# Softmax attention in a two-layer decoder kernel: values and sums of a unit in one set of products, split by DMA, and another order on TensorE

## The chip, the cores and the metric

One core of one Trainium2 chip. The metric is the time of one execution in microseconds (us), taken on the device; the median of several executions counts. A profiled execution of the same program gives the trace.

## The reference

Eight sequences of 128 tokens with 128 features pass through two pre-norm layers. Cut to what matters here:

```python
x = x + L0_attn(norm(x))            # gated linear recurrence, scan over tokens
x = x + L0_xattn(norm(x), ctx)      # 16 heads of 8, rotary, softmax      ("cross")
x = x + L0_ffn(norm(x))             # 16 experts top-4 and two shared
x = x + L1_attn(norm(x))            # two softmax attentions: over all tokens ("long"),
                                    # and within learned segments ("segment"),
                                    # both projected, joined and projected again
x = x + L1_xattn(norm(x), ctx, m)   # softmax attention with a given mask ("given")
x = x + L1_ffn(norm(x))             # 8 experts top-2

def attention(q, k, v):             # the core of each of the four, 16 heads
    s = einsum('bhqd,bhkd->bhqk', q, k) / sqrt(8)     # masked in two of them
    return einsum('bhqk,bhkd->bhqd', softmax(s), v)
```

## The kernel before, in words

One instruction stream for each engine, written out by hand and joined by semaphores: TensorE (PE), VectorE (DVE), ScalarE (ACT), GpSimd (POOL) and SyncE (SP, which issues the loads). An engine takes its instructions in the order in which they are written.

**Units and stages.** Sequences are handled in pairs; a `Pair` is one attention over two sequences, and each of its two sequences is a unit `n` (`s` is 0 or 1). `attention_b` runs the four cross pairs, `attention_de` four long and four segment pairs in turn and then four given pairs: 16 pairs, 32 units. Both are pipelines of stages: `stage(r, p, q, ..)` makes the inputs of pair `r`, the scores and maxima of pair `p` (one behind) and the end of pair `q` (two behind); `late` is a segment pair three behind, whose projection with its long pair is finished then. Each engine has its own `stage` with its own order.

**One unit.** PE projects the inputs (`inputs`); POOL splits queries and keys into a high and a low half-precision part (`split_high`, `split_low`); PE transposes them (`stack_T`) and ACT copies that into `qkT`. `scores` multiplies, with queries on the partitions, eight heads at a time into `sc[0]` and eight into `sc[1]` (`half`). DVE takes the maxima over keys (`maxima`, L1391) and after the second half writes them, split in two, into spare columns of the query stack (L1398, L1400). PE transposes that again (`stack_maxima`, L895), ACT copies it (`stacks_m`), and `scores_T` makes the scores once more with keys on the partitions and the maximum already subtracted, in the same two PSUM pairs of banks. ACT takes the exponential into `probs` (`exp`, L624).

`numerators` (L912) then multiplies the values into the exponentials, 16 products of 128 columns, one for each head group, into `AV`; `sums` (L919) does the same with `ones_pad` into `SUMS`, so that each row of features meets its own head's sum on the same partition. In the code PE puts `numerators` ahead of the wait for the maxima (`u_m`), and `sums` behind the transposes. `normalise` on DVE takes the reciprocal of `SUMS` (L1406) and multiplies `AV` by it; both read PSUM. The output projection (`outputs`, `late_projections`, `late_transposes`, `late_fusion`) follows.

**Order in a stage before.** PE: scores(p,0,0), scores_T(q,1,1), stack_T(p,1), transposes of r's inputs, late transposes, scores_T(q,1,0), scores(p,0,1), inputs(r,0), numerators(q,1), maxima of (p,0), sums(q,1), late fusion, scores(p,1,0), scores_T(p,0,1), stack_T(r,0), scores_T(p,0,0), scores(p,1,1), inputs(r,1), projections of q, numerators(p,0), maxima of (p,1), sums(p,0). DVE: maxima(p,0,0), normalise(q,0), maxima(p,0,1), the rest of the first half, maxima(p,1,0), additions of late, normalise(q,1), maxima(p,1,1), the rest. A score set waits until the exponential or the maximum that read its banks last has gone by. `keep_busy` gives PE products of 512 columns that nobody reads, at the start and the end of a pipeline.

## Time and profile before

| | |
|---|---|
| median of 3 runs | 485.23 us (483.99 to 487.8) |
| profiled execution | 485.42 us, its span 483.6 us |
| PE busy | 427.8 us, 88% of the span |
| DVE busy | 361.4 us, 75% |
| ACT busy | 269.8 us, 56% |
| POOL busy | 163.6 us, 34% |
| mean granted clock of TensorE | 0.965 of full speed |

The span runs from the first to the last instruction. Busy time is the time in which an engine has an instruction under way; products on PE overlap. The granted clock is a share of full speed (1.0 is 2.4 GHz, 0.5 is 1.2 GHz). In groups of instructions, "idle before" is the idle time of the engine just ahead of them, with what ended it. In the chain and in timelines `xN` counts merged instructions, weight loads included in the chain; an f32 product is two instructions.

### The profile page before, as it was taken

The numbers are of one execution on the slowest core, as the hardware profiler recorded it, in microseconds if no ns is written. First come the engines' busy times: TensorE is split into PE (matmuls) and PEld (weight loads), VectorE is DVE, ScalarE is ACT, GpSimd is POOL, SyncE is SP. The second block draws the span as 40 slices with busy tenths as digits, with TensorE's granted clock in tenths as the row PEclk, the third lists the DMA queues.
The fourth block names the chain that finished last, engine by engine and source line by source line (L and its number), as shares of the span: only waits on it lengthen the run. The fifth ranks groups of instructions, "written<-read, shape, count | busy, mean of one in ns | idle before, by whom it ended". The sixth has DMA issues, their size and how long they took to land.

```text
span 483.6 us, 14168 instructions
## 1 busy us (share of the span) xinstructions
PE 427.8 (88%) x5669; PEld 279.1 (58%) x5669; DVE 361.4 (75%) x906; ACT 269.8 (56%) x399; POOL 163.6 (34%) x297
## 2 busy tenths in 40 slices
PE   8997888898679999878887987789989999999996
PEld 3554665665346666446565655545554556777775
DVE  3766477678898888657868688467666785999995
ACT  2513555552746777266656666335455577777763
POOL 6113323302458877442424324122334011211110
PEclk9899699899999999979999999699999999999999
DMA  8000000000011141000000000000000001121101
GB/s 273 2 2 11 13 19 18 20 3 0 16 35 50 49 112 67 2 1 3 2 3 3 3 1 3 1 23 3 24 3 1 3 3 43 54 78 47 44 1 45
DMA packets 9082, 13.10 MB, mean 27 GB/s; under 512 B 1466, under 2 KB 7490, under 8 KB 9026
## 3 DMA queue, kind: packets, MB, share of 16 engines
q1 hardware_dynamic: 8884, 12.25, 8.3%
q8 instruction: 41, 0.67, 0.6%
q14 instruction: 13, 0.11, 0.1%
q10 hardware_dynamic: 144, 0.07, 0.1%
HBM read 11.79 MB, written 0.52 MB: 25 GB/s over the span
## 4 chain that ended last, share of the span: by engine, by line
PE 61%; DVE 26%; ACT 4%; issue 4%; POOL 3%; DMA 1%; DVEq 0%; POOLq 0%; ACTq 0%
DVE smax L1391 10%; PE bk L919 5%; PE sc L861 4%; PE bk L912 3%; PE bk L1242 3%; PE bk L1232 3%; PE bk L1234 3%; DVE inv_sum L1406 3%; PE sc L1092 3%; PE sc L1094 3%; PE sc L1093 3%; PE bk L895 2%; PE bk L963 2%; DVE gated L1733 2%; PE bk L786 2%
## 5 line engine op out<-in xcount | busy, mean ns | idle before, releaser
L1391 DVE TENSOR_REDUCE smax<-sc 128x8 f32<-128x1024 f32 x64 | 78.1, 1220 | 60.2 <-PE sc L861 60.2
L624 ACT ACTIVATE probs<-sc 128x1024 f32<-128x1024 f32 x64 | 65.2, 1025 | 58.8 <-PE sc L861 58.6
L1721 DVE SCALAR_TENSOR_TENSOR x_all<-bk,comb,x_all 128x128 f32<-128x128 f32 x192 | 53.7, 342 | 1.4 <-PE bk L1242 1.3
L545 POOL TENSOR_TENSOR gated_lo<-gated,gated_hi 128x512 f16<-128x512 f32 x36 | 41.7, 1160 | 27.7 <-ACT gated_hi L705 26.4
L740 ACT ACTIVATE probs<-sc,w 128x512 f32<-128x512 f32 x64 | 40.8, 686 | 15.5 <-PE sc L1094 15.4
L912 PE MATMUL bk<-probs,v_pad 128*32 128x128 f32 x1024 | 37.1, 289 | 4.2 <-issue 2.9
L1799 DVE TENSOR_TENSOR p_lo<-probs,p_hi 128x1024 f16<-128x1024 f32 x32 | 38.4, 1223 | 2.9 <-ACT p_hi L747 2.4
L452 POOL TENSOR_TENSOR w_lo<-w,w_hi 128x1024 f16<-128x1024 f32 x8 | 18.0, 2250 | 60.1 <-ACT w_hi L620 60.1
L861 PE MATMUL sc<-qmT,qkT 32*128 32x128 f16 x512 | 26.1, 221 | 13.4 <-DVE smax L1391 12.7
L643 ACT ACTIVATE qmT<-bk 128x512 f16<-128x512 f16 x32 | 19.1, 597 | 32.9 <-PE bk L895 32.9
L919 PE MATMUL bk<-probs,ones_pad 128*32 128x128 f32 x1024 | 37.1, 289 | 0.0
L639 ACT ACTIVATE qkT<-bk 128x1024 f16<-128x1024 f16 x32 | 32.6, 1020 | 7.9 <-PE bk L840 7.9
L705 ACT ACTIVATE gated_hi<-gated 128x512 f16<-128x512 f32 x36 | 22.6, 630 | 25.0 <-DVE gated L1733 24.9
L1191 PE MATMUL bk<-w_hi,gated_hi 128*128 128x128 f16 x144 | 26.0, 219 | 9.8 <-issue 3.8
L912 PEld LDWEIGHTS bk<-probs,v_pad 128*32 128x32 f32 x1024 | 28.0, 115 | 10.9 <-issue 9.3
L1406 DVE RECIPROCAL inv_sum<-bk 128x128 f32<-128x128 f32 x32 | 30.4, 949 | 1.8 <-PE bk L919 1.8
L489 POOL CAST q_stack<-qkv 128x256 f16<-128x256 f32 x16 | 6.4, 402 | 72.4 <-PE bk L895 32.1
L919 PEld LDWEIGHTS bk<-probs,ones_pad 128*32 128x32 f32 x1024 | 28.1, 116 | 3.9 <-issue 1.0
L1232 PE MATMUL bk<-w_hi,p_hi 128*128 128x128 f16 x256 | 30.3, 219 | 0.0
L1234 PE MATMUL bk<-w_lo,p_hi 128*128 128x128 f16 x256 | 30.3, 219 | 0.0
L861 PEld LDWEIGHTS sc<-qmT,qkT 32*128 32x128 f16 x512 | 15.4, 94 | 25.2 <-issue 24.2
L861 PE MATMUL sc<-qkT 24*128 24x128 f16 (+1 forms) x512 | 26.3, 221 | 0.6 <-ACT probs L624 0.6
(256 smaller groups left out, 1070.5 us busy)
## 6 DMA issues: line engine op xcount, KB each, us to landing
w<-in_w SPq DMA_DIRECT2D x8, 514.0 KB, 4.0
w<-in_w SPq DMA_DIRECT2D x18, 192.0 KB, 2.3
wd<-in_wd SPq DMA_DIRECT2D x1, 644.0 KB
x_all<-in_x SPq DMA_DIRECT2D x2, 256.0 KB, 3.5
ctxT<-in_ctx_t SPq DMA_DIRECT2D x4, 128.0 KB, 2.9
ctx_tok<-in_ctx SPq DMA_DIRECT2D x4, 128.0 KB, 2.1
mask_in<-in_mask SPq DMA_DIRECT2D x4, 128.0 KB, 2.5
out<-x_all SPq DMA_DIRECT2D x1, 512.0 KB, 3.2
```

Source lines behind the costliest of these rows:

```text
L545: pool.tensor_tensor(gated_lo[:, k % DEPTH, :], gated[:, k % DEPTH, :], gated_hi[:, k % DEPTH, :], ALU.subtract).then_inc(c_glo, 1)
L624: act.activation(probs[:, n % 2, half, :], sc[half][:, :], ACT.Exp, scale=HD ** -0.5).then_inc(u_exp, 1)
L740: act.activation(hid[:, k % 2, fc, :], (bank_a, bank_b, bank_c, bank_d)[fc], ACT.Gelu, bias=w1[:, k // 2, 1024 + fc:1025 + fc]).then_inc(f ...
L861: mm = pe.matmul(sc[half][:, jj * 512 + g * 128:jj * 512 + (g + 1) * 128], stationary(r, g), moving(r, g), start=not mask, stop=True, skip ...
L912: pe.matmul(AV[32 * g:32 * g + 32, :], v_pad[:, s, g, 32 * i:32 * i + 32], probs[:, s, i // 2, c], start=i == J - 1, stop=i == 0)
L919: mm = pe.matmul(SUMS[32 * g:32 * g + 32, :], ones_pad[:, 32 * i:32 * i + 32], probs[:, s, i // 2, c], start=i == J - 1, stop=i == 0)
L1232: pe.matmul(dst, hid_hi[:, h, fc, t], w1_hi[:, slot, c], start=b == 0 and fc == 0, stop=False, skip_group_check=True)
L1234: pe.matmul(dst, hid_hi[:, h, fc, t], w1_lo[:, slot, c], start=False, stop=False, skip_group_check=True)
L1391: dve.tensor_reduce(smax[:, s, 8 * half:8 * half + 8], sc[half][:, :].rearrange("p (h k) -> p h k", k=S), X, ALU.max).then_inc(u_max, 1)
L1406: dve.reciprocal(inv_sum[:, s, :], SUMS).then_inc(u_rsum, 1)
L1721: op = dve.scalar_tensor_tensor(x_all[:, bb, :], (bk4, bk5)[k % 2][:, b * 128:(b + 1) * 128], w, x_all[:, bb, :], ALU.mult, ALU.add)
L1799: dve.tensor_tensor(hid_lo[:, k % 2, fc, :], hid[:, k % 2, fc, :], hid_hi[:, k % 2, fc, :], ALU.subtract).then_inc(f_lo, 1)
```

## The change

*One set of products.* `v_pad` now holds, for each group and half, 16 columns a head pair: values in the even ones, a 1 in the odd ones. `weigh` (8 products for each half, 16 a unit) gives values and sums together, on alternating partitions, into `WEIGHTED`, 256 columns. `numerators`, `sums` and `ones_pad` go.

*Copy and DMA.* ACT copies `WEIGHTED` into `weighted_sb` (`weighted_out`); SP moves it with two DMAs within SBUF into `num_sum`, which puts values and sums of a feature on the same partition (`move_weighted`). `normalise` waits for those and reads SBUF. Features come out in another order, so that the rows of the output weights are reordered beforehand, and the addition of a given pair is two instructions with a permuted pattern in place of one.

*Order on PE.* scores(p,0,0) goes to the end of the stage before, scores(p,1,0) right behind the maxima of (p,0), scores(p,1,1) ahead of scores_T(p,0,0); half of `weigh` stands where `numerators` stood and half behind those scores; the projections are taken apart by unit and moved, late transposes and fusion go to the stage's second half. `qkT` has three buffers.

*Unread products.* `stack_maxima` issues four products of 256 columns ahead of its wait for `u_m`, wherever another stack follows.

*DVE.* normalise(q,0) and the short rows go behind both maxima of (p,0), normalise(q,1) and the additions of `late` behind both of (p,1). `lone` and `lone_x` have two buffers. ACT's order follows.

```diff
+            def move_weighted(n):
+                s = n % 2
+                sp.wait_ge(u_avs, n + 1)
+                if n >= 2:
+                    sp.wait_ge(u_norm, n - 1)
+                for half in range(2):
+                    sp.dma_start(num_sum[64 * half:64 * half + 64, s, :, :], weighted_sb[:, s, half, :])\
+                      .then_inc(u_moved[s], 16)
...
+            def weighted_out(n, s):
+                act.wait_ge(u_av, n + 1)
+                if n >= 2:
+                    act.wait_ge(u_moved[s], 32 * (n // 2))
+                act.activation(weighted_sb[:, s, :, :], WEIGHTED.rearrange("p (h q) -> p h q", h=2), ACT.Copy)\
+                   .then_inc(u_avs, 1)
...
             def stack_maxima(p, s, following):
                 n, q_all = p.n + s, stacks_of(p)[0]
-                pe.wait_ge(u_m, n + 1)
                 if following:
                     pe.wait_ge(u_qkT, n + 2)
+                    for _ in range(4):
+                        pe.matmul(bk7[:, 256:512].rearrange("p (g q) -> p g q", g=2), ident_h[:, :],
+                                  ident_h[:, :].unsqueeze(1).to_broadcast([128, 2, S]), start=True, stop=True)
+                pe.wait_ge(u_m, n + 1)
...
+            def weigh(n, s, half, r):
+                if half == 1:
+                    pe.wait_ge(u_vpad, n + 1)
+                    if n >= 1:
+                        pe.wait_ge(u_avs, n)
+                    if r and r.kind == "cross":
+                        pe.wait_ge(v_sb, r.n + 2 - s)
+                pe.wait_ge(u_exp, 2 * n + 2 - half)
+                for jj in range(2):
+                    for g in range(G):
+                        c = slice((jj * G + g) * 128, (jj * G + g + 1) * 128)
+                        mm = pe.matmul(WEIGHTED[32 * g:32 * g + 32, 128 * half:128 * half + 128],
+                                       v_pad[:, s, 2 * g + half, 32 * jj:32 * jj + 32], probs[:, s, half, c],
+                                       start=jj == 0, stop=jj == 1)
...
+                if late:
+                    late_transposes(late)
+                if q and q.kind == "segment":
+                    late_projection(q, r, 0)
+                elif q and q.kind == "cross" and not last:
+                    output(q, 0)
                 if p:
+                    scores(p, 1, 1)
                     scores_T(p, 0, 0, True)
-                    scores(p, 1, 1)
                 if r:
                     inputs(r, 1, q)
...
-                    numerators(p.n, 0, r)
-                    stack_maxima(p, 1, r)
-                    sums(p.n, 0)
+                if p:
+                    weigh(p.n, 0, 1, r)
+                    stack_maxima(p, 1, r)
+                if r:
+                    scores(r, 0, 0)
+                if p:
+                    weigh(p.n, 0, 0, r)
+                if late:
+                    late_fusion(late, r)
...
             def normalise(q, s):
                 n = q.n + s
-                dve.wait_ge(u_av, n + 1)
-                dve.reciprocal(inv_sum[:, s, :], SUMS).then_inc(u_rsum, 1)
+                dve.wait_ge(u_moved[s], 32 * (n // 2) + 32)
+                dve.reciprocal(inv_sum[:, s, :], num_sum[:, s, 1, :]).then_inc(u_rsum, 1)
```

## Rows read from the trace of the kernel before

**Rows 1.** The windows view of two neighbouring stages: stretch, length, busy time by engine, clock, DMA

```profile
238.00:251.20 13.20, 12.40 (x237) 8.74 (x237) 8.53 (x19) 7.89 (x12) 3.73 (x10) 1.00 0.01 3
251.20:265.00 13.80, 10.52 (x240) 7.74 (x240) 12.35 (x29) 8.91 (x11) 5.49 (x16) 1.00 0.01 2
```

**Rows 2.** The chain that ended last: start us, length us, what

```profile
65.56 1.24 DVE smax L1391
...
80.72 1.24 DVE smax L1391
...
257.74 1.13 DVE smax L1391
258.88 0.88 DVE inv_sum L1406
...
262.22 1.01 PE bk L919 x32
...
285.14 1.13 DVE smax L1391
...
344.25 1.24 DVE smax L1391
...
359.85 1.24 DVE smax L1391
```

**Rows 3.** Groups of 238 to 292.4 us: busy, mean ns, idle before and releaser

```profile
L1391 DVE TENSOR_REDUCE smax<-sc 128x8 f32<-128x1024 f32 x16 | 19.5, 1218 | 9.2 <-PE sc L861 9.2
L624 ACT ACTIVATE probs<-sc 128x1024 f32<-128x1024 f32 x16 | 16.4, 1024 | 15.3 <-PE sc L861 15.3
...
L643 ACT ACTIVATE qmT<-bk 128x512 f16<-128x512 f16 x8 | 4.8, 597 | 4.9 <-PE bk L895 4.9
```

**Rows 4.** The timeline of ACT: a copy of 128x256 out of PSUM

```profile
244.70 0.38 ACT L580 ACTIVATE xnT<-bk 128x256 f32<-128x256 f32 x1
```

**Rows 5.** The DMA view (KB each, us to landing) and SP's timeline

```profile
ident<-in_ident ACTq DMA_DIRECT2D x1, 64.0 KB, 2.5
...
decay_in<-in_decay SPq DMA_DIRECT2D x1, 1.0 KB, 4.8
...
324.53 0.43 SPq L384 DMA_DIRECT2D mask_in<-in_mask  x1
```

**Rows 6.** The timeline of PE: start us, length us, line, what, idle before

```profile
249.20 0.23 PE L786 MATMUL bk<-bias,ones_h 2*128 2x128 f16 x1
...
250.79 0.23 PE L861 MATMUL sc<-qkT 30*128 30x128 f16 x2
...
253.13 0.91 PE L982 MATMUL bk<-wd,xnT 128*128 128x384 f32 x2
253.88 0.51 PE L990 MATMUL bk<-wd,xnT 128*128 128x8 f32 x4
...
255.66 0.40 PE L895 MATMUL bk<-ident_h,q_seg 128*128 128x128 f16 x4 [0.27 <-DVE q_seg L1400]
255.99 1.08 PE L919 MATMUL bk<-probs,ones_pad 128*32 128x128 f32 x32
...
257.36 0.40 PE L838 MATMUL bk<-ident_h,q_stack 128*128 128x128 f16 x4
257.59 0.39 PE L840 MATMUL bk<-ident_h,k_stack 128*128 128x128 f16 x4
```

**Rows 7.** The timeline of PE: four unread products of 512 columns

```profile
372.01 1.04 PE L938 MATMUL bk<-ident_h 128*128 128x512 f16 x4
```

**Rows 8.** The timeline of DVE: the first of the segment codes

```profile
255.48 0.17 DVE L1432 TENSOR_REDUCE seg_m<-bk 128x2 f32<-128x16 f32 x1
```

**Rows 9.** The timeline of DVE: a reciprocal in the last drain

```profile
384.01 0.96 DVE L1406 RECIPROCAL inv_sum<-bk 128x128 f32<-128x128 f32 x1 [0.29 <-PE bk L919]
```

**Rows 10.** The windows view at the hand-over to the given pairs

```profile
301.00:303.00 2.00, 0.79 (x31) 0.52 (x20) 1.89 (x4) 1.14 (x2) 1.56 (x4) 0.94 0.00 0
303.00:305.00 2.00, 1.99 (x32) 1.69 (x36) 0.00 (x0) 0.60 (x1) 0.00 (x0) 0.50 0.00 0
```

More of the change, by code:

```diff
@@ L389, in _ @@
                 sp.dma_start(w1[:, e, :], A["w1"][e]).then_inc(ld_w1[e], 16)
+            for n in range(UNITS_D, given(0).n):
+                move_weighted(n)
             for i in range(2, B // 2):
@@ L393, in _ @@
                 load_pair(i)
+                for n in range(given(i - 2).n, given(i - 1).n):
+                    move_weighted(n)
+            for n in range(given(B // 2 - 2).n, given(B // 2 - 1).n + 2):
+                move_weighted(n)
             with sp.Fori(1, E1 // 2) as p:
@@ L436, in _ @@
             pool.tensor_copy(bias_hi[:, :], bias_in[:, :]).then_inc(made, 1)
-            pool.memset(v_pad[:, :, :, :], 0.0)
-            pool.memset(ones_pad[:, :], 0.0).then_inc(ready, 1)
+            pool.memset(v_pad[:, :, :, :], 0.0).then_inc(ready, 1)
             pool.wait_ge(ready, 3)
-            pool.memset(own(ones_pad[:, :]), 1.0)
+            for s in range(2):
+                pool.memset(own(s, 1), 1.0)
             pool.memset(k_stack[:, :, :].rearrange("p s (h c) -> p s h c", c=SLOT)[:, :, :, 24:26], MAX_SCALE)\
@@ L654, in stage @@
                     values_in(r, 0)
+                if r and r.kind in ("long", "segment"):
+                    inputs(r, 0)
+                if p:
+                    stacks_m(p.n, 0)
+                if q:
+                    weighted_out(q.n + 1, 1)
+                if p:
+                    exp(p.n, 1)
                 if late:
@@ L658, in stage @@
                        .then_inc(d_shT, 1)
+                if r and p:
+                    stacks(r.n, 0)
                 if p:
-                    stacks(p.n + 1, 1)
-                if r and r.kind in ("long", "segment"):
-                    inputs(r, 0)
-                if p:
-                    stacks_m(p.n, 0)
-                    exp(p.n, 1)
                     exp(p.n, 0)
@@ L674, in stage @@
                         inputs(r, 1)
-                if q and q.kind == "segment":
-                    act.wait_ge(d_short_ps, q.i + 1)
-                    act.activation(longT[:, :, :].rearrange("p s t -> p (s t)"), bk4[:, 0:256], ACT.Identity,
-                                   bias=lt_bo[:, 0:1]).then_inc(d_long, 1)
                 if p:
@@ L877, in scores @@
                     pe.wait_ge(u_exp, 2 * n - 1)
-                heads(p, s, half, rows, lambda r, g: qkT[r, s, g, :], lambda r, g: qkT[r, s, 4 + g, :],
+                heads(p, s, half, rows, lambda r, g: qkT[r, n % 3, g, :], lambda r, g: qkT[r, n % 3, 4 + g, :],
                       False).then_inc(u_s, 1)
@@ L1110, in stage @@
                     keep_busy(bank_d, 2)
-                if late:
-                    late_transposes(late)
+                if p:
+                    scores(p, 0, 1)
                 if q:
@@ L1499, in outputs @@
                     dve.wait_ge(given_ps, q.i + 1)
-                    dve.tensor_tensor(both(q.i), at, both(q.i), ALU.add).then_inc(x_end, 1)
+                    for s in range(2):
+                        xs = x_all[:, 2 * q.i + s, :].rearrange("p (g h c) -> p h g c", g=G, h=2)
+                        op = dve.tensor_tensor(xs, at[:, s, :].rearrange("p (h g c) -> p h g c", g=G, h=2), xs, ALU.add)
+                    op.then_inc(x_end, 1)
                 elif q.kind == "segment":
@@ L1661, in stage @@
                     maxima(p, 1, 0)
-                if late:
-                    outputs(late)
                 if last == LN_C:
                     route_scores(0)
+                if p:
+                    maxima(p, 1, 1)
+                if r and r.kind == "given":
+                    inputs_given(r, q)
+                if r and r.kind == "cross":
+                    rotate(r, 1)
+                if r and r.kind == "long":
+                    inputs_segment(segment(r.i))
                 if q:
@@ L1671, in stage @@
                     route1_weights(0)
-                if p:
-                    maxima(p, 1, 1)
                 if ahead:
                     norm_apply(0, 4, ahead, at=4)
-                if r and r.kind == "given":
-                    inputs_given(r)
+                if late:
+                    outputs(late)
                 if nxt and nxt.kind == "given":
```

190 lines of the change are left out of this document (93 added, 97 removed).

## Prediction

> **What bounds the kernel now.** I read the totals first: TensorE (PE) is busy 88% of the span and VectorE (DVE) 75%, but the busy share of a stage says little, so I went on to the stages by windows, then to the chain that ended last, then to single instructions. The change touches only the softmax attention: four cross pairs (about 36 to 109 us) and twelve pairs of the second layer (about 195 to 387 us). In two neighbouring stages PE is busy 12.40 of 13.2 us and 10.52 of 13.8, DVE 8.53 and 12.35 [rows 1]: neither engine is full in both. The chain shows why: it goes DVE, PE, DVE within every unit. A reduce of the first half's maxima, then the reciprocal of the unit two behind (0.88), the second reduce, the transposes of the maxima, then the 16 sums matmuls (1.01), which nobody on the chain needs, and only then the scores for which the next reduce waits [rows 2]. So two things stand on the path that needn't: the reciprocal between two reduces, and the sums between the transposes and the next scores. The groups say the same: 16 reduces had 9.2 us of idle time before them, all ended by the scores on PE [rows 3].
>
> Stage lengths, from reduces of the same place: a long and a segment stage together 27.4 us (257.74 to 285.14), a cross stage 15.2 (65.56 to 80.72), a given stage 15.6 (344.25 to 359.85) [rows 2].
>
> **The change, part by part.** *One pass.* Values and sums come from one set of 16 matmuls (two halves of 8) where there were 32. A set takes 1.01 us [rows 2], so PE loses 1.0 us in each of 32 units, 32 us in all: that is the gain if all of it lay on the path.
>
> *The copy and the DMA.* ScalarE (ACT) now copies 128x256 out of PSUM, as it does for xnT in 0.38 [rows 4]. ACT is then at about 9.5 of a 12.3 us stage; in a long stage its exponentials (1.02) and copies put the copy of the transposed maxima some 0.7 us later than PE would. Two DMAs of 64 KB within SBUF follow. The trace has none inside SBUF; the nearest is 64 KB from HBM, 2.5 us from issue to landing, and an issue holds SP 0.43 [rows 5]. I take 3.0 us from the end of the copy to the landing of the second; the far end is the 4.8 us of the slowest small transfer [rows 5], the near end I put at 1.5. DVE waits for the landing in order, so its reduces stand behind it. Where does it reach that wait? The normalisation of the first unit now stands behind both reduces and the split of maxima, about 2.2 us after the exponential that opens the stage has ended; the copy of that unit ended 1.3 to 2.0 us before that exponential's end. That leaves 3.5 to 4.2 us: hidden at 3.0, with 0.5 to spare. The second unit has over 4. SP itself does nothing else there, except that context and mask loads and the loads of expert weights now queue behind the moves; those weights are wanted tens of us after the last move, so I take nothing.
>
> *The order.* The scores of the next unit go ahead of the transposes' wait or straight behind it, and qkT has a third buffer for that. I follow one half-stage (one unit) from the end of an exponential E. Floor, by the durations of [rows 2, 3, 6]: scores 0.2 and 0.2 until DVE has them, reduce 1.22 and split 0.5, transposes 0.4, ACT copy 0.6, transposed scores 0.35, exponential 1.02 and some 0.4 of hand-overs: 4.9 us. On top comes what PE has queued ahead of the transposes: in a segment stage scores 0.2, transposed scores 0.2, inputs 1.0 (0.75 for the product [rows 6] and its bias), counts 0.2, half of the weighing 0.5, the unread products 0.45. Four of 512 columns took 1.04 as a group [rows 7], so four of 256 are taken at 0.45 to 0.5; they begin only when PE comes to them, so they fill a wait in part and add the rest. PE is ready for the transposes 2.6 us after E, DVE's maxima at 2.2: PE is 0.4 late.
>
> Written out, first and second half: a long stage 5.6 (ACT is late) and 7.0, where fusing the finished segment pair (1.59 from 249.20 to 250.79 [rows 6]) now stands at the stage's end; a segment stage 5.2 and 5.7. Behind the second half DVE must do the segment codes (2.26 from 255.48 to 257.74 [rows 2, 8]), a normalisation 1.25, an addition 0.4 and the next first reduce: 0.2 late in the long stage, 0.5 in the segment one (normalisation, lone rows, layer norm). Sum 24.2, and 0.4 for what follows on tiles: 24.6 against 27.4, so 1.4 a stage. Six full stages: -8.4, and -0.5 for the first.
>
> Cross, by the same steps (rotation 1.25 on DVE, splitting 1.7 on POOL, both beside PE's inputs; PE must still wait 0.6 for the copy of the values): 6.5 and 6.9 against 15.2, 1.8 a stage; two full stages and two at half: -5. Given: every set of scores has a mask product in front, a half is 6.7 and 7.1, but DVE (two reduces, masks, statistics, two additions in place of one) is about 1.1 late: 14.9 against 15.6 here, more in the stage before it, and the stage where segments hand over to given pairs runs in part at the low clock (below). Five stages: -8 (between -4 and -14).
>
> *The drains.* After each layer's last pair nothing covers copy and DMA: 0.4 + 3.0, less the sums (1.0) and 0.2 of wait: +2.2, twice, +4.4. The reciprocal that followed the sums at once at 384.01 [rows 9] waits for the landing instead, and the first norm of the feed-forward part waits for it.
>
> *Edits with one answer:* reordered weight rows come from the host, mix_rep lies on qkT long before that is used, the second buffer of lone and the added waits (on scores that PE issued a half-stage earlier) cost nothing, since DVE meets them with the work done; were that wrong, DVE's masks would wait up to one reduce, 1.2.
>
> *Tiles.* Four transposes followed by four others take 0.23 until the next begin (257.36 to 257.59); followed by the 32-column sums, 0.33 (255.66 to 255.99) [rows 6]: 0.1 for the change of shape. The new order has one more such change in a unit, 3 us in all if on the path, of which I took about half above. The Trainium skill has a rule that speaks against the order: TensorEngine Tiling, Key Properties, says that changing the tiling mode drains TensorE. It gives no price; the 0.1 agrees with it, and with all changes on the path the time would be 2 us above mine.
>
> **Sum.** -8.9 - 5 - 8 + 4.4 = -17.5. The profiled execution took 485.42 us (span 483.6 and 1.8 around it), 0.2 over the median of 485.23. 485.4 - 17.5 is about 468.
>
> **Rivals.** *More gain:* all the sums were on the path and DVE, freed of its waits, stays full: 32 saved, 4.4 given back, and a few us less at the low clock: 455. For it: 9.2 us of idle DVE in two pairs of stages [rows 3]. Against: PE's own queue, above. *Little gain:* PE stays late by the unread products (0.45 x 30 = 13 us) and the in-order DVE eats the rest: 478. For it: PE at 12.40 of 13.2 [rows 1]. *The DMA is late:* at 4.8 us in place of 3.0 DVE stands 1.3 us at each first normalisation, 14 stages, 18 us: 486, no change; it decides from 3.5 us. *The low clock, slower:* where PE had been busy 0.79 of 2 us, at the hand-over to the given pairs, its granted clock (0.94 in that stretch) was 0.50 in the next, half of full speed, thus 1.2 GHz [rows 10]. With half of the weighing gone and PE still waiting for DVE, such falls may come in ordinary stages. A stage's 9 to 11 us of PE work then takes about twice as long, some 8 us more. Two such stages eat the gain, four give 468 + 32 = 500. Against: the share of PE work in a stage stays about 0.75 to 0.95 by my schedule, and the unread products fill part of the waits. That the change doesn't do what it says is the second rival: the sums gone, but replaced on PE by unread work.
>
> **How the numbers follow.** Forecast 468 with a chance of 0.50 (its own range 461 to 475); more gain 0.20; little gain 0.12; late DMA 0.07; low clock 0.11. The range that leaves out no more than 2 in 10 goes from 453, below the second case, to 482. A measurement can tell 1%, about 4.9 us, from no change. Faster by more: 0.50 + 0.20 + most of the little gain, 0.79; within 1%: 0.09; slower: 0.12.
>
> **What the profile after would show.** Right: the sums' group gone and the weighing at half of the two groups' time; reduces with less than half the idle time before them; a long and a segment stage together near 24.6; reciprocals that wait for DMA only in the two drains; 2 us more between a layer's last weighing and the next norm. Wrong: reciprocals that wait for the DMA in every stage (landing over 3.5 us); a granted clock of 0.5 in stages where it was 1.0; PE idle before the transposes, which would mean that the unread products cost nothing and DVE alone decides.

## The result and the profile after

The changed kernel took 481.8 us (median of 4, 475.05 to 487.6) beside 484.81 us for the one before on the same chip (483.99 to 487.8). The ratio is 0.985, with a 95% interval of 0.980 to 0.989; a second set of four executions gave 485.91 beside 485.0, ratio 0.991 (0.982 to 1.000). These ratios leave out the two longest of each four executions, in which TensorE's clock was low (0.931 to 0.945); that the changed kernel has such executions is part of its cost, told below. So the gain is 4 to 7 us at best, and near nothing by the medians. 17.5 were forecast.

The profiled execution of the changed kernel took 484.09 us (span 482.3, mean granted clock 0.943; before 0.965). As the clock is 1.0 or 0.5, the time at the low clock is 2 x span x (1 - mean clock): 55 us here, 34 before. That is the first sign of where the gain went.

First what went as forecast. The windows view of two neighbouring full stages, first reduce to first reduce (stretch, length, busy time by engine, clock, DMA): the two of the kernel before, then the same two of the changed one ([rows 1] is cut at other places):

```profile
243.68:257.66 13.98, 12.08 (x246) 8.91 (x247) 10.06 (x22) 8.56 (x13) 3.86 (x11) 1.00 0.01 3
257.66:270.72 13.06, 10.88 (x232) 7.61 (x230) 10.85 (x27) 8.23 (x11) 5.36 (x16) 1.00 0.01 3
```

```profile
247.19:259.81 12.62, 11.76 (x181) 7.98 (x179) 10.98 (x25) 8.90 (x16) 4.72 (x14) 1.00 0.09 27
259.81:271.81 12.00, 11.34 (x185) 7.62 (x183) 10.46 (x26) 9.11 (x13) 4.77 (x12) 1.00 0.07 19
```

Together 24.62 us, where 24.6 was forecast; before it was 27.04 here and 27.4 one stage further on. TensorE (PE) is busy 93 and 94% of them, 86 and 83% before. A part of the chain of waits in that stretch (start, length, what), against [rows 2]:

```profile
248.55 0.40 PE sc L899 x8
248.95 0.14 PE bk L824
249.10 0.84 PE bk L1017 x2
249.94 0.57 PE bk L952 x16
250.51 0.54 PE bk L932 x4
251.06 0.22 PE bk L936 x4
251.28 0.33 PE sc L899 x8
251.61 0.62 PE bk L952 x16
```

Before, the chain went from DVE to PE and back in every unit. Now most of it stays on PE: scores, inputs, half of the weighing (L952), the unread products (L932), the transposes of the maxima (L936), scores, the other half. Of the chain's pieces in these two stages PE has 15.9 us, DVE 5.8 (most of it at the end of the second) and ACT 2.4; before, PE had 8.2 and DVE 17.4. The groups of 238 to 292.4 us (busy, mean ns | idle before, releaser), against [rows 3], say the same from the other side:

```profile
L1442 DVE TENSOR_REDUCE smax<-sc 128x8 f32<-128x1024 f32 x18 | 21.9, 1219 | 7.6 <-PE sc L899 7.6
L647 ACT ACTIVATE probs<-sc 128x1024 f32<-128x1024 f32 x18 | 18.5, 1029 | 4.3 <-PE sc L899 4.0
```

The exponentials' idle time fell from 15.3 to 4.3 us. The reduces still wait 0.42 us each (0.58 before), so "less than half", named as a sign, did not come. Over the whole run, by groups and by the DMA view:

```profile
L952 PE MATMUL bk<-probs,v_pad 128*32 128x128 f32 x1024 | 45.7, 303 | 3.2 <-ACT qkv L653 2.7 <-issue 0.5
...
L1457 DVE RECIPROCAL inv_sum<-num_sum 128x128 f32<-128x128 f32 x32 | 30.3, 946 | 8.7 <-DMA num_sum<-weighted_sb 8.6
...
L673 ACT ACTIVATE weighted_sb<-bk 128x256 f32<-128x256 f32 x32 | 12.3, 385 | 16.9 <-PE bk L952 16.9
```

```profile
num_sum<-weighted_sb SPq DMA_DIRECT2D x64, 64.0 KB, 2.1
```

The copy costs 0.385 us (0.38 taken). A DMA takes 2.1 us from its issue to its landing, that is, until the waiting engine may go on; the landing of the second comes 2.75 us behind the end of the copy, where 3.0 was taken. The reciprocals wait for the DMA 8.6 us in all, in two places only, the drains. The first is this (timeline; idle time and its releaser in brackets):

```profile
104.46 0.95 DVE L1457 RECIPROCAL inv_sum<-num_sum 128x128 f32<-128x128 f32 x1 [4.47 <-DMA num_sum<-weighted_sb]
105.73 0.68 DVE L1573 TENSOR_TENSOR xT_lo<-xnT_all,xT_hi 128x512 f16<-128x512 f32 x1
...
106.48 0.39 PE L1119 MATMUL sc<-xT_hi,w_hi 128*128 128x512 f16 x1 [2.50 <-DVE xT_lo L1573]
```

VectorE (DVE) sits 4.47 us at the head of its stage; behind it stands the low part of the experts' input, and PE waits 2.50 us for that. Then the clock falls, as the windows show:

```profile
104.00:106.00 2.00, 0.00 (x0) 0.00 (x0) 1.43 (x3) 0.38 (x1) 0.00 (x0) 1.00 0.11 33
106.00:108.00 2.00, 1.52 (x6) 0.55 (x6) 1.57 (x6) 1.40 (x2) 0.00 (x0) 0.81 0.53 135
108.00:110.00 2.00, 2.00 (x8) 1.11 (x7) 1.77 (x6) 0.74 (x2) 0.00 (x0) 0.50 0.57 193
```

The other falls are of the kind of [rows 10], but in more places: 48 to 66 us (cross), 213 to 219 and 233 to 240 (filling of the second layer), 297 to 305 and 316 to 321 (hand-over to the given pairs), 384 to 387 (second drain). The kernel before had falls at 47 to 57, 91 to 95, 211 to 217, 303 to 310 and 313 to 316 us. Here is one in the changed kernel:

```profile
231.00:233.00 2.00, 1.34 (x28) 0.93 (x24) 1.97 (x4) 1.86 (x3) 1.26 (x5) 1.00 0.13 38
233.00:235.00 2.00, 1.24 (x11) 0.85 (x11) 1.95 (x3) 0.97 (x2) 0.00 (x0) 0.63 0.14 40
235.00:237.00 2.00, 2.00 (x20) 1.00 (x19) 0.87 (x4) 0.93 (x2) 0.10 (x1) 0.50 0.00 0
```

and the same stretch of a later run (the one with the drains' order changed, whose instructions are the same up to the end of this stretch but for the first drain):

```profile
231.00:233.00 2.00, 1.34 (x36) 0.90 (x24) 1.93 (x5) 1.67 (x3) 1.24 (x5) 1.00 0.05 13
233.00:235.00 2.00, 1.24 (x19) 0.71 (x14) 1.97 (x3) 1.18 (x2) 0.02 (x1) 1.00 0.22 65
235.00:237.00 2.00, 2.00 (x40) 1.34 (x38) 1.90 (x7) 1.16 (x3) 0.93 (x3) 1.00 0.00 0
```

PE is equally busy in both, 1.34 and 1.24 of 2 us, with the same two pauses (0.66 us for an exponential, 0.76 for a reduce). In one the clock falls to half, in the other it stays. The eight executions of the changed kernel differ by up to 13.7 us, and their time follows the clock. The two extremes give a price: 475.05 us (span 473.3, clock 0.969, 29 us low) and 488.74 (487.0, 0.931, 67 us low), so 13.7 us for 38, or 0.36 us for each us at the low clock (0.35 by a line through all eight).

### The profile page after: what moved, and what is told of

Same layout as the page of the kernel before. It is cut to its first block, busy times and chain, and to the rows that moved or that the text cites. A ratio compares the mean times of both kernels' runs of the same rounds, so it can differ in the third digit from the quotient of the medians.

```text
span 482.3 us, 12495 instructions
## 1 busy us (share of the span) xinstructions
PE 428.6 (89%) x4765; PEld 268.3 (56%) x4765; DVE 363.8 (75%) x910; ACT 279.9 (58%) x431; POOL 165.3 (34%) x297
## 4 chain that ended last, share of the span: by engine, by line
PE 63%; DVE 20%; ACT 8%; issue 4%; POOL 2%; DMA 2%; SPq 0%; DVEq 0%; POOLq 0%; ACTq 0%
PE bk L952 6%; PE sc L899 6%; DVE smax L1442 4%; ACT probs L647 3%; PE bk L1293 3%; PE bk L1283 3%; PE bk L1285 3%; PE sc L1133 3%; PE sc L1135 3%; PE sc L1134 3%; PE bk L932 3%; PE bk L1017 2%; PE bk L998 2%; PE bk L824 2%; DVE gated L1788 2%
## 5 line engine op out<-in xcount | busy, mean ns | idle before, releaser
L952 PE MATMUL bk<-probs,v_pad 128*32 128x128 f32 x1024 | 45.7, 303 | 3.2 <-ACT qkv L653 2.7
L743 ACT ACTIVATE gated_hi<-gated 128x512 f16<-128x512 f32 x36 | 22.7, 630 | 24.7 <-DVE gated L1788 24.6
L1457 DVE RECIPROCAL inv_sum<-num_sum 128x128 f32<-128x128 f32 x32 | 30.3, 946 | 8.7 <-DMA num_sum<-weighted_sb 8.6
L952 PEld LDWEIGHTS bk<-probs,v_pad 128*32 128x32 f32 x1024 | 26.8, 117 | 15.1 <-issue 10.7
L899 PEld LDWEIGHTS sc<-qkT 24*128 24x128 f16 (+1 forms) x512 | 15.8, 96 | 22.6 <-issue 19.4
L439 POOL TENSOR_SCALAR ln_var<-mv 128x2 f32<-128x2 f32 (+1 forms) x18 | 4.5, 250 | 67.0 <-DVE mv L1343 66.8
L1133 PE MATMUL sc<-xT_hi,w_hi 128*128 128x512 f16 x64 | 24.8, 387 | 2.0 <-DVE xT_lo L1573 2.0
```

What stands on the lines that cost most here:

```text
L899: mm = pe.matmul(sc[half][:, jj * 512 + g * 128:jj * 512 + (g + 1) * 128], stationary(r, g), moving(r, g), start=not mask, stop=True, skip ...
L952: mm = pe.matmul(WEIGHTED[32 * g:32 * g + 32, 128 * half:128 * half + 128], v_pad[:, s, 2 * g + half, 32 * jj:32 * jj + 32], probs[:, s, h ...
L1133: pe.matmul(bank, w1_hi[:, slot, c], xT_hi[:, t], start=True, stop=False)
```

## The experiments

Theory: the schedule gave what was forecast in the full stages, and pauses of PE at filling, hand-over and drains took it back through the low clock. Rivals: the unread products fill PE's queue; the removed sums had not been on the path; the landing is late. All edits are to the changed kernel, but for before_hold, which edits the kernel before. The runs were taken on five chips, the kernel before beside each (medians 484.55 to 485.17). Times are medians; "low" is the time at the low clock in the profiled execution.

| run | us (n) | ratio to before (95%) | span, clock, low |
|---|---|---|---|
| after_again | 485.91 (4) | 0.991 (0.982 to 1.000) | 487.0, 0.931, 67 |
| no_unread | 498.42 (4) | 1.029 (1.022 to 1.035) | 495.3, 0.891, 108 |
| drain_fix | 479.84 (4) | 0.987 (0.981 to 0.993) | 478.4, 0.957, 41 |
| weigh_twice | 494.27 (4) | 1.019 (1.013 to 1.024) | 495.0, 0.972, 28 |
| hold | 471.94 (4) | 0.977 (0.973 to 0.981) | 468.0, 0.986, 13 |
| hold_drain | 472.49 (4) | 0.977 (0.973 to 0.981) | 467.4, 0.990, 9 |
| cross_values | 477.18 (4) | 0.988 (0.983 to 0.993) | 472.3, 0.969, 29 |
| order_back | 483.18 (10) | 0.997 (0.994 to 1.000) | 480.2, 0.955, 43 |
| best | 469.33 (6) | 0.967 (0.964 to 0.971) | 467.4, 0.985, 14 |
| unread_twice | 478.22 (4) | 0.989 (0.984 to 0.993) | 475.8, 0.989, 10 |
| slow_move | 492.58 (4) | none | 488.4, 0.963, 36 |
| before_hold | 478.02 (4) | 0.986 (0.982 to 0.990) | 476.8, 0.989, 10 |
| hold_part | 468.41 (4) | 0.966 (0.963 to 0.969) | 468.7, 0.985, 14 |
| best_part | 466.62 (6) | 0.965 (0.962 to 0.968) | 464.8, 0.987, 12 |
| drain_order | 469.7 (4) | 0.970 (0.966 to 0.975) | 467.8, 0.986, 13 |
| best_order | 467.08 (6) | 0.962 (0.958 to 0.967) | 465.5, 0.985, 14 |

**after_again**: no edit.

> The changed kernel, unaltered, for a second profile. Theory of the clock (the schedule gained what the stages' sum says, and pauses of TensorE at the fill, the hand-over and the two drains then cost some of it at the low clock): executions with a mean granted clock of 0.96 to 0.97 come near 473 to 476 us, those of 0.93 to 0.95 at 481 to 487, some 0.35 us for each us more at the low clock; a long and segment pair takes 24.6 us at either. Rival (the order of the stages itself cost what the sums brought): the time doesn't follow the clock, 480 at any of them.

478.31, 484.28, 487.54 and 488.74 us at clocks of 0.962, 0.942, 0.945 and 0.931: the time follows the clock but for one, and at 0.96 it is 478, some 2 us over the range named. The full stages again took 24.5 us a pair.

**weigh_twice**: each half of the weighing issued twice.

```diff
-                for jj in range(2):
+                for jj in (0, 1, 0, 1):
```

> Each half of the weighing is issued twice with the same result, which puts back on TensorE the instructions of the removed sums and nothing else (16 instructions a unit and half, 1.43 us a unit by the busy time of 45.7 us for 32 units). If TensorE is the bound of the steady stages, these grow by 2.8 us each less what idle time they fill, and the time by 30 to 45 us. If the sums lay beside other work, the time grows by under 10 us.

The second products cost 71.6 - 45.7 = 25.9 us of PE by their group (0.81 a unit), not 1.43 a unit. First reduces of every other stage, in the timeline of DVE:

```profile
249.34 1.21 DVE L1442 TENSOR_REDUCE smax<-sc 128x8 f32<-128x1024 f32 x1
...
277.11 1.21 DVE L1442 TENSOR_REDUCE smax<-sc 128x8 f32<-128x1024 f32 x1
```

A pair takes 27.8 us, 3.2 longer, which is all of 4 x 0.81. So such products are on the path of these stages in the changed kernel; for the kernel before, [rows 2] had the sums on the chain. But the whole run is only 8 to 12 us longer than the changed kernel's two medians: with the products back, the low time is 28 us in place of 55 to 67. At 0.36 us a us the two spans would, by estimate, be 485 and 462.5 without any low clock, 22.5 apart. Products like the removed sums cost PE time and hold the clock.

**no_unread**: the loop of four unread products left out of the split of maxima.

> The four unread products of 256 columns left out, all else as changed. If they take TensorE time that the queue hasn't got (0.45 us in front of the transposes, 31 units, in stages where TensorE is the bound), the time falls by 8 to 14 us and the pair of stages from 24.6 to about 23.8. If they lie in a wait for the maxima, the pair stays at 24.6 and the time within 2 us. If they hold the clock, TensorE runs at the low clock inside the steady stages (granted clock below 0.9 between 218 and 296 us) and the time is 490 or more.

The four products hold the clock, above all in the cross layer: without them it stood at 0.50 from 46 to 108 us, with them it was back at 1.0 from 66 us on. The windows view without them:

```profile
60.00:80.00 20.00, 18.74 (x175) 11.77 (x175) 11.69 (x24) 9.00 (x14) 5.40 (x13) 0.50 0.05 15
```

In the second layer three pairs ran at the full clock. The first, right behind a fall, took 25.0 us; the next two took 23.6 and 24.7, where the changed kernel took 24.6 and 25.6. So at the full clock the four cost some 0.9 to 1.0 us a pair, about half of the 4 x 0.45 that they occupy, and the 498 us are the clock's.

**order_back**: PE's scores at their old places.

```diff
+                if p:
+                    scores(p, 0, 0)
                 if p and not q:
                     keep_busy(bank_d, 7)
...
                 if p:
                     stack_maxima(p, 0, True)
-                    scores(p, 1, 0)
                 if q:
                     weigh(q.n + 1, 1, 0, r)
 
                 if p:
+                    scores(p, 1, 0)
                     scores_T(p, 0, 1, True)
...
-                if r:
-                    scores(r, 0, 0)
```

> One pass, DMA and unread products as changed, but TensorE's scores back at their places of before: the next unit's scores at the head of its stage and behind the second half of the weighing. If the order carries part of the gain, a long and segment pair of stages takes 25.5 to 27 us in place of 24.6 and the time rises by 6 to 14 us. If the sums alone carried it, the pair stays within 0.3 us of 24.6.

At the full clock a pair took 25.3 us (257.81 to 283.07) in place of 24.6, and the next 25.6 with either order. So this order of the scores is worth some 0.6 of the 2.8 us, less than the 25.5 to 27 expected would say, and the time did not rise by the 6 to 14. The rest is the one pass together with what was moved beside it (projections, DVE's order), which no run takes apart. The cross stages took 14.7 and 14.8, as with the new order.

**unread_twice**: eight unread products at each split in place of four, on the kernel with the pauses filled (hold, below).

> The kernel with the pauses filled, and eight unread products in place of four at every split of maxima: the suspected cost doubled while the clock is held. If TensorE's own queue stands in front of the transposes in every stage, each of 31 units pays 0.45 us, the time rises by 10 to 14 us and a long and segment pair goes from 24.5 to 26.3. If the four lie in the wait for the maxima, with 0.4 us or more to spare, the pair stays. Between these, a pair of about 25.4 would say that half of the splits wait for the maxima and half for TensorE.

A pair takes 26.1 to 26.3 us (24.5 with four) and a cross stage 15.6 (14.8 with four): 0.4 us a unit, all of it on the path. So no room is left behind the four, and by no_unread about half of these is on the path too. The rival "PE stays late by the unread products" has this much truth. The time rose by 6.3 us only, not by the 10 to 14 expected: from the last segment pair's first reduce to the last one it took 70.0 us, with four 69.8 (68.3 in hold_drain, whose clock did not fall there), and the clock was somewhat higher (0.981 to 0.993 against 0.976 to 0.986).

**hold**: unread products in the pauses that stand ahead of a fall of the clock.

```diff
-                    for _ in range(4):
+                    for _ in range(11 if p.kind == "given" and p.i == 0 and s == 0 else 4):
...
+                pause = q and p and r and {(1, "segment"): (9, 10), (0, "given"): (9, 16), (1, "given"): (9, 14)}\
+                    .get((r.i, r.kind))
+                if pause:
+                    pe.wait_ge(qkv_sb, min(r.n - UNITS_D, 16))
+                    fill(bk5[:, 384:512], pause[0])
                 if p:
                     scores(p, 0, 1)
+                if pause:
+                    fill(bk5[:, 384:512], pause[1])
...
+                if r and r.kind == "cross" and p and not q:
+                    fill(bk7[:, 256:512], 6)
                 if r:
                     stack_T(r, 0)
...
+                if p and not q:
+                    fill(*((bk4[:, 0:256], 5) if p.kind == "cross" else (bk6[:, 0:256], 12)))
                 if p:
                     scores(p, 1, 1)
```

> Further unread products, only in pauses that the trace of the changed kernel shows ahead of a fall of the clock: in the second stage of each layer (11 of 256 columns in the cross layer, 12 of 256 in the second layer), in the fourth stage of the second layer (19 of 128), and in the two stages of the hand-over to the given pairs (25 and 23 of 128, and 7 of 256). Theory of the clock: TensorE keeps the high clock there, its low stretches shrink from some 55 us to 10 to 20, the drains' two alone, and the time falls by 9 to 13 us against the changed kernel, to 467 to 472. Rival (the falls come from something else, or the products push what follows them back): the low stretches stay, or go and the time stays above 477.

468.0 us of span with 13 us low, 10 to 14 us faster than the changed kernel's two medians. The products are read by nobody, and the full pairs stay at 24.5 us: what they change is the clock. The same place as above, by windows:

```profile
224.00:226.00 2.00, 1.91 (x24) 1.20 (x23) 1.96 (x3) 1.19 (x2) 0.00 (x0) 1.00 0.14 42
```

**before_hold**: the kernel before, filled in its own pauses in the same manner (before the first split of maxima and the scores of each layer's second stage, and in the two stages of the hand-over).

> The kernel before, with unread products in the pauses that its own trace shows ahead of falls of the clock (second stage of each layer, hand-over to the given pairs), and no other edit. If the clock is worth the same there, its 34 us at the low clock shrink to 10 to 15 and the time falls by 6 to 10 us to 475 to 479, some 5 to 9 us above the changed kernel filled likewise; that difference is then what the change is worth at a held clock. If the pauses of before didn't matter, the time stays at 484.

As expected: 478.02, low 34 to 10 us. So at a held clock the change is worth 471.94 - 478.02 = -6.1 us (two chips; by the ratios to the kernel before it is 4.7, by the two profiled executions 8.8). The low clock takes some of that away again: filling gave the kernel before 7 us and the changed one 10 to 14.

**cross_values**: the cross pairs' values in a bank of their own.

```diff
-                act.activation(qkv[:, s, 2 * D:], bk6[:, 384:512], ACT.Copy).then_inc(v_sb, 1)
+                act.activation(qkv[:, s, 2 * D:], bk4[:, 0:128], ACT.Copy).then_inc(v_sb, 1)
...
-                    if r and r.kind == "cross":
-                        pe.wait_ge(v_sb, r.n + 2 - s)
```

> In the cross stages the values go into another PSUM bank than the weighing, so that the weighing needn't wait for ScalarE's copy of the values. If TensorE's own queue bounds the cross stages, as the trace of the changed kernel says (it comes to the transposes of the maxima 1.9 us after VectorE has them), the two waits of 0.63 and 0.78 us leave the path and a cross stage falls from 14.9 to 13.3 to 13.9 us, the time by 3 to 5 us at the same clock. If POOL's splitting of the rows or VectorE bounds them, the stage stays at 14.9.

Behind it stands this of the changed kernel (timeline of a cross stage): DVE has split the maxima at 77.25, and PE comes to the transposes at 79.17, after a wait for the values' copy, half of the weighing and the unread products.

```profile
77.02 0.23 DVE L1451 SCALAR_TENSOR_TENSOR q_stack<-smax,q_stack 128x16 f16<-128x16 f32 x1
...
78.14 0.64 PE L952 MATMUL bk<-probs,v_pad 128*32 128x128 f32 x16 [0.63 <-ACT qkv L653]
...
78.72 0.61 PE L932 MATMUL bk<-ident_h 128*128 128x256 f16 x4
```

With the values elsewhere the waits are gone, and the windows view of that stage shows 13.7 us at the full clock in place of 14.93 (the changed kernel first):

```profile
73.92:88.85 14.93, 12.56 (x185) 8.47 (x186) 10.50 (x21) 8.95 (x15) 4.52 (x12) 1.00 0.06 19
...
68.20:81.90 13.70, 12.39 (x187) 8.38 (x186) 10.61 (x21) 8.94 (x15) 4.55 (x12) 1.00 0.07 21
```

So PE's queue, with these two waits, bounded the cross stages. The run as a whole gained less than the 3 to 5 us expected: at the clock of 0.969 it took 474.07 us, the changed kernel 475.05, and at 0.962 476.55 against 478.31.

The Trainium skill (PSUM — Partial Sum Buffer, section on bank collisions) gives the reason for such a wait: accesses of two engines are to be kept apart by bank (the simple version of its rule), not by address. No run here shows a collision.

**slow_move**: three unread DMAs of 64 KB ahead of each move, on the filled kernel.

```diff
+                for k in range(3):
+                    sp.dma_start(unread_sb[:, k, :], ident[:, :]).then_inc(u_unread, 16)
                 for half in range(2):
```

> The kernel with the pauses filled, and three DMAs of 64 KB that nobody reads ahead of every move of values and sums, so that the landing comes some 1.3 us later (three issues of 0.43). The prediction's step: at 3.0 us there is about half a us to spare at the first normalisation of a stage and more at the second. By it VectorE now waits 0.5 to 1 us at the first normalisation in the long and segment stages, the drains lose 1.3 each, and the time rises by 6 to 14 us. If the landing had far more room, only the drains lose and the time rises by 2 to 4.

The two executions with the higher clock took 486.37 and 490.14 us, 14 to 18 over the filled kernel; by the price above some 8 of it is the clock's (36 us low against 13). The reciprocals' group, first here, then of the filled kernel:

```profile
L1483 DVE RECIPROCAL inv_sum<-num_sum 128x128 f32<-128x128 f32 x32 | 30.4, 949 | 30.1 <-DMA num_sum<-weighted_sb 29.9
```

```profile
L1475 DVE RECIPROCAL inv_sum<-num_sum 128x128 f32<-128x128 f32 x32 | 30.3, 946 | 9.1 <-DMA num_sum<-weighted_sb 9.0
```

The landing came 4.6 us behind the end of the copy, 1.9 later than the 2.75 of the filled kernel, not 1.3. Outside the drains eleven normalisations now waited 0.7 to 2.0 us, and the drains had waits of 6.45, 6.06 and 2.49. The trace of the filled kernel gives the room directly: the tightest normalisations of the long and segment stages begin 3.5 to 3.7 us behind the end of their copy (277.92 to 281.38, for one), so 0.7 to 1.0 behind the landing. The prediction had 3.5 to 4.2, and 0.5 to spare at 3.0; but the tightest are the first unit of a long pair and the second of a segment pair, not the first unit everywhere. At its real time the landing is hidden but for the drains and one wait of 0.64 us in the filling stages.

**drain_fix** and **hold_drain**: in the drains ScalarE (ACT) copies the last unit but one ahead of the experts' input, and DVE normalises it behind the low part and the clamp. The second run adds the filled pauses.

```diff
                 if q:
-                    weighted_out(q.n, 0)
+                    if not last:
+                        weighted_out(q.n, 0)
...
                 if ahead:
+                    weighted_out(p.n, 0)
                     evac_parts(ahead, 0)
...
-                if q:
+                if q and not last:
                     normalise(q, 0)
...
                     low_part(last, 0)
                     clamp(last, 0)
+                    normalise(q, 0)
```

> In the two drains the last unit but one is copied out by ScalarE a stage earlier, ahead of the copies for the experts, and VectorE normalises it behind the low part of the experts' input and the router's clamp. If the drains lost 3.4 and 4.0 us to a landing that VectorE sat out at the head of its stage (idle 4.47 and 4.16 us), both waits end, TensorE's pause of 2.50 us before the experts' first product falls under 0.5 us, the low clock behind it goes, and the time falls by 6 to 9 us. If these waits were covered by something else that is late, the time falls by under 2 us.

> The products of the run before and the earlier copy and later normalisation of the drains together. If both losses are separate, 463 to 469 us and a mean granted clock of 0.98 or more; what stays of the drains is one landing in each, some 3 us in which TensorE waits for the normalisation of the last unit. If the falls of the clock only move to the next pause, the clock stays under 0.965 and the time at 474 or more.

The two waits of 4.5 and 4.2 us went (all reciprocals together now wait 2.5 us), and so did PE's pause of 2.50, but PE then waits 2.66 and 3.35 us for the normalisation of the very last unit, whose copy and landing nothing covers. From a layer's last reduce to the norm of the experts' second half it takes 16.6 and 18.0 us, with the first order 17.9 and 18.8 (hold), before the change 15.0 and 15.1. drain_fix is 2 and 6 us under the changed kernel's two medians, where 6 to 9 was expected; in hold_drain as a whole nothing came of it, 472.49, above its range.

**hold_part** and **best_part**: TensorE parts the last pair of each layer, in place of the two DMAs. best_part has the cross values' bank too.

```diff
+                pick = ident[:, :].rearrange("p (m k) -> p k m", k=2)
+                for half in range(2):
+                    for k in range(2):
+                        mm = pe.matmul(bk7[64 * half:64 * half + 64, 256 * s + 128 * k:256 * s + 128 * k + 128],
+                                       pick[:, k, :], weighted_sb[:, s, half, :], start=True, stop=True)
```

> The kernel with the pauses filled and the drains' earlier copy, and the last pair of each layer parted by TensorE (four products with alternate columns of the identity, into PSUM, where VectorE reads them) in place of SP's two DMAs. If the landing itself, 3.1 us behind the copy, is what the drains lose, then from the last reduce to the next layer's first reduce or to the end it takes 106 to 107 and 109 to 110.5 us, as before the change (106.0 and 108.9), in place of 107.6 and 113.5, and the time falls by 4 to 6 us against the same kernel with DMAs there (472.5). If something else is late, the stretches stay as they were.

> The same parting by TensorE in the two drains, with the pauses filled and the values of the cross stages in their own bank. If the four losses found so far (low clock, TensorE's wait in the cross stages, and the landing of each drain) add, 462 to 466 us. If the drains hide it, 467 to 471, as without the parting by TensorE.

468.41 and 466.62: 3 to 4 us less than with the DMAs (472.49, and best's 469.33, which also has unread products in the drains). best_part is 0.6 us over its range. In hold_part it takes 107.2 and 111.8 us from the last reduce on, where 106 to 107 and 109 to 110.5 were expected. The first drain came to 16.1 us (before 15.0). The second stayed at 18.1. By the trace of hold_part DVE was ranking for the router there until 369.07, because ACT's copy of the last unit, waiting for PE, stood ahead of the router's exponential.

**drain_order** and **best_order**: that exponential ahead of the copy, with the DMAs and with PE's parting.

> Pauses filled, drains' earlier copy, DMAs kept; ScalarE's exponential for the router goes ahead of its copy of the last unit, which waits for TensorE's weighing (2.30 us of ScalarE idle in the run with the parting by TensorE). If the order of the engines is what the drain of the second layer still loses, VectorE's ranking ends earlier, but the landing at 12.3 us behind the last reduce then decides alone: the stretch from the last reduce to the end goes from 113.5 to 112.5 us, and the time falls by 1 us or less against 472.5. If the landing isn't in the way, the stretch falls to 110 to 111.

> The same order with the last pair parted by TensorE, so that neither the landing nor the copy stands in the way: the normalisation of the last unit starts some 10.2 us behind the last reduce in place of 12.2, the stretch from the last reduce of the second layer to the end falls to 110 us (108.9 before the change), and the time by 1.5 to 2.5 us to 464 to 465.5. If the order wasn't in the way, the time stays at 466.6.

In the second drain: with the DMAs no change (18.0), the reciprocal waiting 1.72 us for the landing (that the whole run took 2.8 us less than hold_drain isn't explained by this stretch, which stays at 113.5); with PE's parting 17.5, where 16 or so was expected. The time stayed at 467.08, but in two of the six executions, with a clock of 0.993, it was 464.5, as expected of this order. In the profiled one the reciprocal of the first drain waits 4.12 us for PE. That isn't the order's doing: the clock had fallen at 90.4 us, ahead of the exponential that was moved (94.9), where best_part had the same PE work and kept its clock. best_part first, then best_order:

```profile
90.00:92.00 2.00, 1.81 (x27) 1.11 (x23) 1.58 (x6) 0.88 (x3) 0.00 (x0) 1.00 0.28 96
```

```profile
90.00:92.00 2.00, 1.83 (x15) 1.38 (x15) 1.62 (x6) 0.50 (x2) 0.00 (x0) 0.61 0.24 81
```

So the drains lose to the landing in part. Of the first drain's 2.9 us the earlier copy gave back 1.3 and PE's parting 0.5; of the second's 3.7 the earlier copy gave 0.8, and parting and order together 0.5. What keeps the two at 1.1 and 2.4 us over their old length was not settled.

**best**: filled pauses, cross values and drain_fix, with unread products in the drains.

> Three edits together: unread products in the pauses at fill and hand-over, the values of the cross stages in their own bank, and the drains' earlier copy, with unread products also in each drain's wait for the last landing. If the three losses add, a cross stage takes 12.6 to 13.9 us, the granted clock is 0.98 or more in every execution and the time is 463 to 468 us. If the drains' falls of the clock only move on, it stays at 469 to 474 like the runs with fewer edits.

469.33, above the range: the drains' wait is filled but not shortened. Of all kernels best_part has the lowest median, 466.62 us, 3.5% under the kernel before; best_order is not told apart from it (ratios of 0.965 and 0.962).

## Why the prediction was wrong

The forecast of 468 us missed. Three terms of the sum were too good (the wait of the cross stages, the number of full stages, the drains), and the low clock, a rival, was argued away and came. What came is nearest to "little gain" in its number, and in its cause to "low clock" and to these terms. Term by term at a held clock, before_hold against hold_drain (whose body is that of hold), from first and last reduces:

| stretch | before_hold | hold_drain | difference | forecast |
|---|---|---|---|---|
| cross, 42.3 to 95.3 and 40.6 to 91.6 | 53.0 | 51.0 | -2.0 | -5 |
| long and segment, 201.3 to 293.5 and 199.2 to 285.6 | 92.2 | 86.4 | -5.8 | -8.9 |
| last segment pair and given, on to 367.9 and 353.9 | 74.4 | 68.3 | -6.1 | -8 |
| drains, as changed (hold): last reduce to second norm | 15.0, 15.1 | 17.9, 18.8 | +6.6 | +4.4 |
| sum | | | -7.3 | -17.5 |

- *Full stages: right in length and mechanism, wrong in number.* 24.6 us a pair, for the reasons given: the sums were on the path, the order added some 0.6, PE became the bound, and the landing was hidden with 0.7 us or more to spare. But of the seven stages in this stretch only four gained, 1.2 to 1.7 each; the first two and the last gained 0.2 or less. The sum had counted 1.4 for six.
- *Cross: the step "6.5 and 6.9 against 15.2" failed.* A full stage took 14.9. PE was already the one that comes late there. The weighing saves 1.8 us of PE time a stage (4 halves of 1.09 us before and 0.65 after, by the groups of the two filled kernels, 70.0 and 41.5 us for 64 halves), two sets of unread products take 0.9 back, and the wait for the copy of the values, priced at 0.6 once, stands twice, 0.63 and 0.78, in PE's queue: without it the stage took 13.7.
- *Given: within its bounds (-4 to -14), but not by its mechanism.* The sum had DVE 1.1 late and 0.7 gained in the full given stages. First reduce to first reduce these took 16.7 as before and 14.6 in place of 15.0. The gain came from the two stages ahead of them, at the hand-over (2.3 and 1.6; that more would come there held), and from the last pair's part (1.7). The chain of hold_drain from 299.8 to 353.9 lies on PE for 36.4 us and on DVE for 9.2. What makes the gain at the hand-over was not tested.
- *Drains: +2.2 each was too little, it was 2.9 and 3.7.* Copy and landing took 3.2 us, under the 3.4 assumed. But the credit of 1.2 for sums and wait was 0.8 and 0.5: the products of the last unit end 8.2 and 8.8 us behind the start of the last reduce (hold), in place of 8.8 and 9.2 (before_hold). In the second drain they start later, at 7.7 in place of 7.2: DVE now normalises the unit of the pair before ahead of the norm, and PE's transposes of the normed rows follow DVE one by one, 0.26 us apart. And in the order as changed DVE sits out the landing of the last unit but one, and so comes to the last normalisation 0.5 and 0.9 us after its landing.
- *The low clock: priced (0.11), and argued away wrongly.* The case against it looked at the mean share of PE work in a stage. The falls came behind short pauses in stages that aren't full (filling, hand-over) and behind the drains' new waits; some of these the kernel before had too. It cost 3 to 7 us, by how much more the changed kernel gained from filled pauses than the one before.
- *Signs:* right were the sums gone, the pair, the reciprocals that wait in the drains alone, and the longer drains. Wrong were the weighing at half of its time (45.7 us of the two groups' 74.2; 41.5 of 70.0 with the pauses filled) and the reduces' halved idle time. One of the signs of being wrong came too: a clock of 0.5 where it had been 1.0, in the first drain and at 233 to 240 us.

With its pauses filled the changed kernel takes 469.81 us in the profiled execution. That this is near the forecast bears nothing out: filled likewise, the kernel before takes 478.59.

## What to carry over

Work that PE does in a wait may be holding its clock: before taking it out, look in the stages that fill, hand over and drain for pauses that it covers, and fill them with products that nobody reads. Sum a change stage by stage with the in-order queue of each engine written out, also in the first and last stages, where neighbours don't hide anything. And a transfer that replaces a direct read has to be covered in every stage: where the pipeline ends, its whole latency comes back.

## What the runs showed of the hardware

- The clock fell behind two pauses of 0.66 and 0.76 us with PE busy 1.24 to 1.34 of 2 us, and in another execution with the same pauses it did not. In the first drain it fell with PE busy 1.18 and then 0.18 of 2 us (drain_order), and stayed at 1.0 with 0.88 and then 0.46 (drain_fix).
- It also stayed low with PE busy: 0.50 for 20 us in which PE was busy 18.74 (no_unread). With four small products per unit, 0.45 us, it was back at 1.0 there.
- A us at the low clock, which is half of full speed, cost 0.36 us of the run.
- A DMA of 64 KB within SBUF took 2.1 us from issue to landing, and two of them landed 2.75 us behind the copy that they waited for. The Trainium skill (DMA: Bandwidth & Descriptors, section on the anatomy of one DMA) puts a fixed cost of about 2 us on a DMA that GpSimd issues, most of it the receipt of the write; these were issued by SP, and the 2.1 us agree with it.
